# Value projection of an adjacency-masked layer: two products over 512 columns and two over 256 in place of six over 256, with its tiles and the norm matmul moved in the order of work

## The chip, the cores and the metric

The kernel runs on one core of a Trainium2 chip. The metric is the device time of one execution in microseconds (us). In the profile the engines are named PE (TensorE, matmuls), PEld (TensorE's weight loads), DVE (VectorE), ACT (ScalarE), POOL (GpSimd) and SP (the queue that issues transfers).

## The reference

There are 8 batches of 1024 rows with 256 features, float32 throughout. Cut to what matters:

```python
q = einsum('bnd,ed->bne', x, Wq);  k = einsum('bnd,ed->bne', x, Wk);  v = einsum('bnd,ed->bne', x, Wv)
rel = adj.T[None, :, :] * einsum('bnd,bmd->bnm', q, k)
rel = rel / norm(rel, axis=2, keepdims=True)
x = layernorm(x + einsum('bnm,bmd->bnd', rel, v), axis=-1)
```

The kernel folds the weights: scores are x (Wq^T Wk) x^T, and the values are applied last: first Z = rel x, then Z Wv^T. The row norm is applied behind that projection, as a factor per row.

## The kernel before

Each batch is cut into two units of 512 output rows, so there are 16 units (0 to 15, LAST is 15). Float32 accuracy is reached by splitting each operand into a rounded high part and a low remainder, with three products in place of one: high by high, high by low, low by high. A unit consists of eight score tiles of 128 x 512. For a tile PE writes the scores into one of four PSUM banks (`ring`, `scores`), DVE multiplies by the adjacency in place (`mask`), ACT writes the high part (`split_rel`) and the squares (`square`), DVE writes the low part (`rel_split`), and only that releases the bank (`lo_done`). PE then adds the tile to Z in the banks `zt[0]` and `zt[1]` (`rel_x`). Each `scores` and each `rel_x` is six matmuls over 512 columns. In between PE computes two tiles of y for the next unit (`project_y`), which go through the same ring.

When the eight tiles of a unit p have been added to Z, ACT and DVE split Z (`split_zt`, `zt_split`), and PE projects it in four tiles of 128 rows (`finish(p, n)`, n = 0 to 3) during unit u = p + 1. A tile is six matmuls over 256 columns, three for each half of the depth. Two tiles share one PSUM bank: tiles 0 and 1 in `fin[0]`, tiles 2 and 3 in `fin[1]`. The sums of squares go another way: POOL adds the squared tiles (`add_square`), DVE reduces them (`column_sums`, `column_hi`, `column_lo`), and PE sums over partitions by one matmul over 32 columns into the head of `fin[1]` (`norms`). DVE takes its part (`keep_own`, `norm_squares`), and POOL computes the inverse root (`inverse_norm`, a power). DVE then does `xo = fin * rnorm + xo` for each tile (`add_x`, line 910), and the statistics `tile_stats`, `tile_aggr`, `variance`; POOL computes the inverse deviation (`inverse_deviation`), DVE `shift_of`, and ACT normalises (`normalise`). SP stores.

Every engine works through an order written out by hand (`unit`, `last`), in which each instruction waits on semaphores and blocks what stands behind it on its engine. PE's order in `unit` is: scores 0, rel_x 6 of p, scores 1, rel_x 7 of p, scores 2, y tile 0, scores 3, norms of p, rel_x 0, finish 0 and 1, scores 4, rel_x 1, finish 2 and 3, scores 5, rel_x 2, y tile 1, scores 6, rel_x 3, scores 7, rel_x 4, rel_x 5. Unit 15 has its own order (`last`): there Z is formed in two halves of 256 columns (`last_rel_x(m, c)`), and its own projection at the very end uses the ring banks, in the old form. In `last` PE does `last_rel_x(3..7, 0)`, `last_rel_x(3, 1)`, `last_rel_x(4, 1)`, `norms(15)`, `last_rel_x(5..7, 1)` and the four tiles of its own projection. The lines of the waits in question are:

```python
                if n % 2 == 0 and not (at(w, 0) or at(w, LAST)):
                    pe.wait_ge(x_added, w * NT + (n + 2 - NT))
                if n == 2 and not at(w, LAST):
                    pe.wait_ge(own_kept, w + 1)
```

All matmuls are issued by one helper, so they have line 312 in the profile, and names of tiles tell them apart: `ring` with `y_hi` or `y_lo` is a score tile, `ring` with `g_hi` a y tile, `zt` the Z product, `fin` with `wv_hl` the projection, `fin` with `fold` the norm matmul. ACT's high parts have line 542, DVE's low parts line 825, masks line 850.

Of the kernel before, what the change touches and what calls it, by code (L numbers as in the profile page):

```python
# [8 lines left out]
ALU = mybir.AluOpType  # L9
# [3 lines left out]
B, N, D = 8, 1024, 256  # L13
# [70 lines left out]
def build(nc, x, xT, adj, wqk, wvT, out):  # L84
    ctx = ExitStack()
    with ctx:  # L86
# [6 lines left out]
        def sem(name):  # L93
            return ctx.enter_context(nc.semaphore(name))
# [90 lines left out]
        normsq_done = sem("normsq_done")  # L185
        rnorm_done = sem("rnorm_done")

        x_added = sem("x_added")
        stats_done = sem("stats_done")
        aggr_done = sem("aggr_done")  # L190
# [29 lines left out]
        def fin_of(w, n):  # L220
            if at(w, LAST):
                return ring[n][:, 0:D]
            return fin[n // 2][:, (n % 2) * D:(n % 2 + 1) * D]

        def zt_half(t, c):
            return t[:, :, c * D:(c + 1) * D]
# [82 lines left out]
        def _(pe):  # L309
# [136 lines left out]
            def finish(w, n):  # L446
                if at(w, LAST):
                    pe.wait_ge(zt_lo_done, w * KT + (n // 2 + 1))
                elif n == 0:
# [24 lines left out]
            def unit(u, k):  # L474
                p, kp = u - 1, (k - 1) % BODY
                w, kw = u + 1, (k + 1) % BODY
                scores(u, k, 0)
                rel_x(p, kp, 6)
                scores(u, k, 1)
                rel_x(p, kp, 7)  # L480
                scores(u, k, 2)
                project_y(w, kw, 0)
                scores(u, k, 3)
                norms(p)
                rel_x(u, k, 0)
# [12 lines left out]
                rel_x(u, k, 4)  # L498
                rel_x(u, k, 5)

            def last(u, k):
                p, kp = u - 1, (k - 1) % BODY
                scores(u, k, 0)
                rel_x(p, kp, 6)
                scores(u, k, 1)
                rel_x(p, kp, 7)
                scores(u, k, 2)
                scores(u, k, 3)
                scores(u, k, 4)
# [6 lines left out]
                last_rel_x(1, 1)  # L516
                finish(p, 2)
                finish(p, 3)
                scores(u, k, 5)
                last_rel_x(2, 0)  # L520
                last_rel_x(2, 1)
                scores(u, k, 6)
                scores(u, k, 7)
# [183 lines left out]
        def _(pool):  # L707
# [65 lines left out]
            def unit(u, k):  # L773
                odd = k % 2
                add_square(u, k, 1)
                if not odd:
                    split_xn(u, k, 1)
                add_square(u, k, 2)
                if odd:
                    split_xt(u, k, 2)  # L780
# [11 lines left out]
                    split_xn(u, k, 0)  # L792
                else:
                    split_xt(u, k, 1)
                inverse_deviation(u - 1, (k - 1) % BODY, 0, NT, u)
                add_square(u, k, 7)

            def last(u, k):
                for j in (1, 2, 3):
# [23 lines left out]
        def _(dve):  # L823
# [78 lines left out]
            def add_x(w, kw, n):  # L902
                h = kw % 2

                dve.wait_ge(fin_full, w * NT + (n + 1 if at(w, LAST) else n // 2 * 2 + 2))
# [4 lines left out]
                nc.vector.scalar_tensor_tensor(t, fin_of(w, n), rnorm[h][:, n:n + 1], t,  # L910
                                               ALU.mult, ALU.add).then_inc(x_added, 1)

            def tile_stats(w, kw, n):
# [47 lines left out]
            def unit(u, k):  # L961
                p, kp = u - 1, (k - 1) % BODY
                w, kw = u + 1, (k + 1) % BODY
                mask(u, k, 0)
                column_sums(p, kp)
                rel_split(u, k, 0)
                column_hi(p)
# [4 lines left out]
                mask(u, k, 2)  # L972
                zt_split(p, 1)
                rel_split(u, k, 2)
                y_split(w, kw, 0)
                mask(u, k, 3)
                wait_norm(p)
                if not at(u, 1):
                    shift_of(u - 2, k)
                keep_own(p)  # L980
# [9 lines left out]
                add_x(p, kp, 2)  # L990
                tile_aggr(p, kp, 0)
                wait_stats(p, 1)
                add_x(p, kp, 3)
                tile_aggr(p, kp, 1)
                mask(u, k, 5)
                tile_stats(p, kp, 2)
                rel_split(u, k, 5)
                wait_stats(p, 2)
                tile_stats(p, kp, 3)
                tile_aggr(p, kp, 2)  # L1000
                wait_stats(p, 3)
                y_split(w, kw, 1)
                tile_aggr(p, kp, 3)
                mask(u, k, 6)
                variance(p, kp, 0, NT)
                rel_split(u, k, 6)
                mask(u, k, 7)
                rel_split(u, k, 7)

            def last(u, k):  # L1010
                p, kp = u - 1, (k - 1) % BODY
                mask(u, k, 0)
                shift_of(u - 2, k)
                column_sums(p, kp)
                mask(u, k, 1)
                rel_split(u, k, 0)
# [3 lines left out]
                mask(u, k, 2)  # L1020
                rel_split(u, k, 1)
                zt_split(p, 1)
                mask(u, k, 3)
                rel_split(u, k, 2)
                mask(u, k, 4)
# [2 lines left out]
                keep_own(p)  # L1028
                norm_squares(p)
                rel_split(u, k, 4)  # L1030
                for n in (0, 2):
                    add_x(p, kp, n)
                    add_x(p, kp, n + 1)
                    tile_stats(p, kp, n)
                    tile_stats(p, kp, n + 1)
                    wait_stats(p, n + 1)
                    tile_aggr(p, kp, n)
                    tile_aggr(p, kp, n + 1)
                variance(p, kp, 0, NT)
                mask(u, k, 5)  # L1040
                mask(u, k, 6)
                rel_split(u, k, 5)
                mask(u, k, 7)
                rel_split(u, k, 6)
                shift_of(p, kp)
                rel_split(u, k, 7)

                column_sums(u, k)
                column_hi(u)
# [3 lines left out]
                keep_own(u)  # L1053
                norm_squares(u)
                zt_split_half(1)
                add_x(u, k, 0)
                tile_stats(u, k, 0)
                add_x(u, k, 2)
# [6 lines left out]
                add_x(u, k, 3)  # L1065
                tile_stats(u, k, 3)
                last_shift(0, 2)
                wait_stats(u, 3)
# [38 lines left out]
```

## Time and profile before

| | us |
|---|---|
| median of 3 runs (range) | 457.34 (457.03 to 457.54) |
| the profiled execution, its own time | 457.24 |
| its span, first to last instruction | 455.5 |
| PE busy | 447.3 (98%), 2200 matmuls |
| PEld busy | 379.3 (83%) |
| DVE busy | 290.7 (64%), 634 instructions |
| ACT busy | 238.2 (52%) |
| POOL busy | 259.1 (57%) |
| mean granted clock of TensorE | 0.998 of full speed |

The profiled execution took 1.7 us more than its span and 0.1 us less than the median. Busy time of PE says that a matmul was under way; since matmuls overlap in the records (one ends after the next has begun), the time that one takes up in a stream is the distance between starts, not its own duration.

### The profile page before, as it was taken

Reading aid. Unit: us, or ns where it says so; the run is one execution under the profiler, and the core shown is the slowest. Engines: PE = TensorE matmul, PEld = TensorE weight load, DVE = VectorE, ACT = ScalarE, POOL = GpSimd, SP = SyncE. Lnnn points to the kernel's source line nnn. Section 1 sums busy time; section 2 is a strip of 40 time slices with the busy share of each in tenths; the row PEclk is TensorE's granted clock in tenths of the full one; section 3 lists DMA queues with packets and bytes.
Section 4 is the critical chain, followed back from the end, with each engine's and each line's share of the span. In section 5 each row is a group of like instructions: output and inputs, shape, how many; then the busy total and the mean of one; then the engine's idle time right before and its main releaser. Section 6 shows DMA issues by size and latency. Waiting matters only on the chain.

```text
span 455.5 us, 7331 instructions
## 1 busy us (share of the span) xinstructions
PE 447.3 (98%) x2200; PEld 379.3 (83%) x2200; DVE 290.7 (64%) x634; ACT 238.2 (52%) x452; POOL 259.1 (57%) x224
## 2 busy tenths in 40 slices
PE   8999999999999999999999999999999999999994
PEld 7888888888888888888888888888888888888994
DVE  3756666667666666657666576566656676665874
ACT  4745355564554645555465554654556464554643
POOL 5683556645565564755637465574646735564542
PEclk9999999999999999999999999999999999999999
DMA  7930103303042121311213121131302314020012
GB/s 237 412 112 1 48 1 128 104 2 138 3 145 85 47 92 47 138 46 53 85 46 138 46 92 46 63 122 46 128 10 92 98 40 138 1 87 7 22 71 93
DMA packets 11251, 37.72 MB, mean 83 GB/s; under 512 B 1248, under 2 KB 1760, under 8 KB 11232
## 3 DMA queue, kind: packets, MB, share of 16 engines
q1 hardware_dynamic: 11088, 37.36, 23.4%
q8 instruction: 9, 0.15, 0.1%
q10 hardware_dynamic: 144, 0.13, 0.1%
q14 instruction: 10, 0.08, 0.1%
HBM read 29.10 MB, written 8.39 MB: 82 GB/s over the span
## 4 chain that ended last, share of the span: by engine, by line
PE 97%; DMA 1%; DVE 0%; issue 0%; SPq 0%; POOLq 0%; POOL 0%; ACT 0%
PE ring L312 49%; PE zt L312 39%; PE fin L312 9%; DMA raw<-xT 1%; SPq L255 0%; POOLq L86 0%; POOL rstd L735 0%; ACT xo L694 0%; DVE xo L910 0%; DVE xt_hi L839 0%; DVE stats L920 0%; DVE meanvar L926 0%; DVE var_eps L930 0%; DVE shift L942 0%
## 5 line engine op out<-in xcount | busy, mean ns | idle before, releaser
L743 POOL TENSOR_TENSOR sqsum<-sqsum,sq 128x512 f32<-128x512 f32 x112 | 145.7, 1301 | 146.0 <-ACT sq L598 145.7
L542 ACT ACTIVATE rel_hi<-ring 128x512 fp32r<-128x512 f32 x128 | 76.8, 600 | 200.1 <-DVE ring L850 199.9
L825 DVE TENSOR_TENSOR rel_lo<-ring,rel_hi 128x512 fp32r<-128x512 f32 x128 | 88.5, 691 | 105.7 <-ACT sq L598 101.7
L312 PE MATMUL zt<-rel_hi,xn_hi 128*128 128x512 f32 (+1 forms) x272 | 103.9, 382 | 0.0
L312 PE MATMUL zt<-rel_hi,xn_lo 128*128 128x512 f32 (+1 forms) x272 | 102.6, 377 | 0.0
L312 PE MATMUL zt<-rel_lo,xn_hi 128*128 128x512 f32 (+1 forms) x272 | 102.6, 377 | 0.0
L850 DVE TENSOR_TENSOR ring<-ring,adj_sb 128x512 f32<-128x512 f32 x128 | 88.3, 690 | 20.1 <-PE ring L312 19.4
L312 PE MATMUL ring<-y_hi,xt_hi 128*128 128x512 f32 x256 | 100.0, 391 | 0.0
L312 PE MATMUL ring<-y_lo,xt_hi 128*128 128x512 f32 x256 | 100.0, 390 | 0.0
L312 PE MATMUL ring<-y_hi,xt_lo 128*128 128x512 f32 x256 | 99.6, 389 | 0.0
L598 ACT ACTIVATE sq<-ring 128x512 f32<-128x512 f32 x112 | 66.5, 594 | 0.0
L312 PEld LDWEIGHTS zt<-rel_hi,xn_hi 128*128 128x128 f32 x272 | 51.2, 188 | 9.7
L312 PEld LDWEIGHTS zt<-rel_hi,xn_lo 128*128 128x128 f32 x272 | 51.1, 188 | 9.5
L312 PEld LDWEIGHTS zt<-rel_lo,xn_hi 128*128 128x128 f32 x272 | 51.2, 188 | 9.0
L312 PEld LDWEIGHTS ring<-y_hi,xt_lo 128*128 128x128 f32 x256 | 48.1, 188 | 10.2
L312 PEld LDWEIGHTS ring<-y_hi,xt_hi 128*128 128x128 f32 x256 | 48.2, 188 | 9.1
L312 PEld LDWEIGHTS ring<-y_lo,xt_hi 128*128 128x128 f32 x256 | 48.2, 188 | 8.9
L312 PE MATMUL fin<-wv_hl,zt_hi 128*128 128x256 f32 x240 | 44.1, 281 | 0.0
L312 PEld LDWEIGHTS fin<-wv_hl,zt_hi 128*128 128x128 f32 x240 | 39.1, 190 | 2.4
L910 DVE SCALAR_TENSOR_TENSOR xo<-fin,rnorm,xo 128x256 f32<-128x256 f32 x60 | 26.9, 471 | 18.8 <-POOL rnorm L730 12.1
L758 POOL TENSOR_TENSOR xn_lo<-raw,xn_hi 128x512 fp32r<-128x512 f32 x28 | 36.3, 1296 | 0.0
L750 POOL TENSOR_TENSOR xt_lo<-raw,xt_hi 128x512 fp32r<-128x512 f32 x28 | 36.3, 1296 | 0.0
(66 smaller groups left out, 482.5 us busy)
## 6 DMA issues: line engine op xcount, KB each, us to landing
xo<-x SPq DMA_DIRECT2D x16, 512.0 KB, 3.3
out<-xo SPq DMA_DIRECT2D x15, 512.0 KB, 2.6
raw<-xT SPq DMA_DIRECT2D x14, 512.0 KB, 3.4
raw<-x SPq DMA_DIRECT2D x14, 512.0 KB, 3.3
adj_sb<-adj SPq DMA_DIRECT2D x8, 512.0 KB, 8.0
raw<-xT SPq DMA_DIRECT2D x4, 256.0 KB, 5.1
wqk_sb<-wqk SPq DMA_DIRECT2D x2, 256.0 KB, 2.8
out<-xo SPq DMA_DIRECT2D x3, 128.0 KB, 1.9
```

What stands on the lines that cost most here:

```text
L312: return nc.tensor.matmul(o, l, r, start=start, stop=stop, skip_group_check=shared)
L542: return nc.scalar.activation(dst, src, ACT.Copy)
L598: nc.scalar.activation(dst[:, :], ring[s_bank(u, k, j)][:, :], ACT.Square).then_inc(squared, 1)
L743: nc.gpsimd.tensor_tensor(sqsum[h][:, :], sqsum[h][:, :], sq[(ADDS * h + j - 1) % 2][:, :], ALU.add).then_inc(added, 1)
L750: nc.gpsimd.tensor_tensor(xt_piece(xt_lo[nb], i), raw_xt(i), xt_piece(xt_hi[nb], i).bitcast(F32), ALU.subtract).then_inc(xt_lo_done, 1)
L758: nc.gpsimd.tensor_tensor(xn_piece(xn_lo, i), raw_xn(u, i), xn_piece(xn_hi, i).bitcast(F32), ALU.subtract).then_inc(xn_lo_done, 1)
L825: return nc.vector.tensor_tensor(dst, src, hi.bitcast(F32), ALU.subtract)
L850: nc.vector.tensor_tensor(t, t, adj_sb[:, j, (k % 2) * HALF:(k % 2 + 1) * HALF], ALU.mult).then_inc(masked, 1)
L910: nc.vector.scalar_tensor_tensor(t, fin_of(w, n), rnorm[h][:, n:n + 1], t, ALU.mult, ALU.add).then_inc(x_added, 1)
```

## The change

The projection of units 0 to 14 is computed with the high and the low part of the weights side by side as one operand of 512 columns: for each half of the depth one matmul of the high part of Z over 512 columns (which gives the main product in columns 0 to 255 and the product with the low weights in columns 256 to 511), and one of the low part of Z over 256 columns. A tile now fills a whole bank, `fin[n % 2]`, and DVE adds it up in two instructions, `add_main` and `add_cross`. PE waits at finish 1 for `keep_own`, at finish 2 for the cross add of tile 0, at finish 3 for that of tile 1. `norms` goes in front of y tile 0; finish 0 and 1 go behind scores 4, finish 2 behind rel_x 2, finish 3 behind rel_x 3. The aggregation and variance of a unit's last tile go to the head of the unit after next, and POOL's `inverse_deviation` with them. `last` is rearranged on DVE and POOL. The projection of unit 15 keeps its form.

```diff
-                if n % 2 == 0 and not (at(w, 0) or at(w, LAST)):
-                    pe.wait_ge(x_added, w * NT + (n + 2 - NT))
-                if n == 2 and not at(w, LAST):
+                if n == 1:
                     pe.wait_ge(own_kept, w + 1)
+                if n >= 2:
+                    pe.wait_ge(x_added, w * NT + (n - 1))
                 n_ = slice(n * P, (n + 1) * P)
-                o = fin_of(w, n)
+                w_ = [wv_hl[:, d, :, :].rearrange("p h e -> p (h e)") for d in range(KT)]
+                mm(fin[n % 2][:, :], zt_hi[:, 0, n_], w_[0], True, False)
                 for d in range(KT):
-                    mm(o, zt_hi[:, d, n_], wv_hl[:, d, 0, :], d == 0, False)
-                    mm(o, zt_hi[:, d, n_], wv_hl[:, d, 1, :], False, False)
-                    last = mm(o, zt_lo[:, d, n_], wv_hl[:, d, 0, :], False, d == KT - 1)
+                    mm(fin_of(w, n), zt_lo[:, d, n_], wv_hl[:, d, 0, :], False, False)
+                last = mm(fin[n % 2][:, :], zt_hi[:, 1, n_], w_[1], False, True)
                 last.then_inc(fin_full, 1)
...
                 scores(u, k, 2)
+                norms(p)
                 project_y(w, kw, 0)
                 scores(u, k, 3)
-                norms(p)
                 rel_x(u, k, 0)
+                scores(u, k, 4)
                 finish(p, 0)
                 finish(p, 1)
-                scores(u, k, 4)
                 rel_x(u, k, 1)
-                finish(p, 2)
-                finish(p, 3)
                 scores(u, k, 5)
                 rel_x(u, k, 2)
+                finish(p, 2)
                 project_y(w, kw, 1)
                 scores(u, k, 6)
                 rel_x(u, k, 3)
+                finish(p, 3)
                 scores(u, k, 7)
...
```

DVE, in the head and the middle of `unit`:

```diff
+                if not at(u, 1):
+                    wait_stats(u - 2, 3)
                 mask(u, k, 0)
+                if not at(u, 1):
+                    tile_aggr(u - 2, k, 3)
+                    variance(u - 2, k, 0, NT)
                 column_sums(p, kp)
...
                 rel_split(u, k, 3)
-                norm_squares(p)
-                add_x(p, kp, 0)
-                add_x(p, kp, 1)
                 mask(u, k, 4)
+                add_main(p, kp, 0)
+                add_main(p, kp, 1)
+                rel_split(u, k, 4)
+                add_cross(p, kp, 0)
+                add_cross(p, kp, 1)
+                mask(u, k, 5)
                 tile_stats(p, kp, 0)
-                rel_split(u, k, 4)
+                rel_split(u, k, 5)
...
```

POOL in `unit` has `inverse_deviation(u - 2, ...)` behind `add_square(u, k, 1)` where it had `inverse_deviation(u - 1, ...)` ahead of `add_square(u, k, 7)`. In `last`, POOL and then DVE:

```diff
-                inverse_norm(u - 1, (k - 1) % BODY)
-                add_square(u, k, 4)
+                inverse_norm(u - 1, (k - 1) % BODY)
+                for j in (4, 5, 6, 7):
+                    add_square(u, k, j)
                 inverse_deviation(u - 1, (k - 1) % BODY, 0, NT, u)
-                for j in (5, 6, 7):
-                    add_square(u, k, j)
                 inverse_norm(u, k)
...
+                rel_split(u, k, 5)
+                mask(u, k, 6)
+                add_main(p, kp, 3)
+                add_cross(p, kp, 3)
+                tile_stats(p, kp, 2)
+                tile_stats(p, kp, 3)
+                wait_stats(p, 3)
+                mask(u, k, 7)
+                tile_aggr(p, kp, 2)
+                tile_aggr(p, kp, 3)
                 variance(p, kp, 0, NT)
...
                 rel_split(u, k, 6)
+                rel_split(u, k, 7)
                 shift_of(p, kp)
-                rel_split(u, k, 7)
```

Behind these, unchanged, DVE does `column_sums(u, k)`, `column_hi(u)`, `column_lo(u)`.

## Rows read from the trace of the kernel before

**Rows 1.** The page, part 4: the chain that ended last, by engine and line.
```profile
PE 97%; DMA 1%; DVE 0%; issue 0%; SPq 0%; POOLq 0%; POOL 0%; ACT 0%
PE ring L312 49%; PE zt L312 39%; PE fin L312 9%; DMA raw<-xT 1%; SPq L255 0%; POOLq L86 0%; POOL rstd L735 0%; ACT xo L694 0%; DVE xo L910 0%; DVE xt_hi L839 0%; DVE stats L920 0%; DVE meanvar L926 0%; DVE var_eps L930 0%; DVE shift L942 0%
```

**Rows 2.** The chain in order of time, one unit: start, length, engine, tile, instructions.
```profile
202.84 4.08 PE ring L312 x18
206.92 0.01 PE fin L312
206.93 1.49 PE zt L312 x6
208.42 1.42 PE fin L312 x12
209.84 1.39 PE ring L312 x6
211.23 1.36 PE zt L312 x6
212.59 1.43 PE fin L312 x12
214.02 1.39 PE ring L312 x6
```

**Rows 3.** Timeline of PE, same unit: start us, duration us, instruction.
```profile
197.23 0.39 PE L312 MATMUL ring<-y_hi,xt_hi 128*128 128x512 f32 x1
...
206.75 0.18 PE L312 MATMUL fin<-colsum_hl,fold 128*128 128x32 f32 x1
206.78 0.48 PE L312 MATMUL zt<-rel_hi,xn_hi 128*128 128x512 f32 x1
...
224.77 0.39 PE L312 MATMUL ring<-y_hi,xt_hi 128*128 128x512 f32 x1
```

**Rows 4.** Timeline of the weight loads (PEld) behind the norm matmul, same unit.
```profile
206.76 0.19 PEld L312 LDWEIGHTS zt<-rel_hi,xn_hi 128*128 128x128 f32 x1
206.87 0.19 PEld L312 LDWEIGHTS zt<-rel_lo,xn_hi 128*128 128x128 f32 x1
```

**Rows 5.** Timeline of DVE, same unit; in brackets the idle time before, and its releaser.
```profile
199.80 0.71 DVE L875 TRANSPOSE_TENSOR_REDUCE colsum<-sqsum 128x16 f32<-128x512 f32 x1 [0.31 <-POOL sqsum L743]
200.72 0.69 DVE L825 TENSOR_TENSOR rel_lo<-ring,rel_hi 128x512 fp32r<-128x512 f32 x1 [0.20 <-ACT sqsum L598]
...
202.12 0.17 DVE L825 TENSOR_TENSOR colsum_hl<-colsum,colsum_hl 128x16 fp32r<-128x16 f32 x1
...
205.73 0.68 DVE L825 TENSOR_TENSOR zt_lo<-zt,zt_hi 128x512 fp32r<-128x512 f32 x1
...
208.25 0.69 DVE L850 TENSOR_TENSOR ring<-ring,adj_sb 128x512 f32<-128x512 f32 x1
...
210.16 0.69 DVE L825 TENSOR_TENSOR rel_lo<-ring,rel_hi 128x512 fp32r<-128x512 f32 x1 [0.40 <-ACT sq L598]
```

**Rows 6.** Timeline of ACT, same unit: the normalisation of four tiles.
```profile
209.94 2.07 ACT L616 ACTIVATE xo<-xo,shift,rstd 128x256 f32<-128x256 f32 x4
```

**Rows 7.** Groups of instructions: count, busy us, mean ns, and idle time before them.
```profile
L910 DVE SCALAR_TENSOR_TENSOR xo<-fin,rnorm,xo 128x256 f32<-128x256 f32 x60 | 26.9, 471 | 18.8 <-POOL rnorm L730 12.1 <-issue 6.0 <-PE fin L312 0.7
L735 POOL TENSOR_TENSOR rstd<-var_eps,minus_half 128x4 f32<-128x4 f32 x15 | 15.3, 1022 | 3.4 <-DVE var_eps L930 3.4
```

**Rows 8.** Timeline of PE in unit 15.
```profile
441.20 0.28 PE L312 MATMUL zt<-rel_hi,xn_lo 128*128 128x256 f32 x1
441.32 0.39 PE L312 MATMUL zt<-rel_hi,xn_hi 128*128 128x256 f32 x1
441.54 0.28 PE L312 MATMUL zt<-rel_lo,xn_hi 128*128 128x256 f32 x1
...
443.58 0.18 PE L312 MATMUL fin<-colsum_hl,fold 128*128 128x32 f32 x1
```

**Rows 9.** Timeline of DVE in unit 15.
```profile
438.65 0.70 DVE L850 TENSOR_TENSOR ring<-ring,adj_sb 128x512 f32<-128x512 f32 x1
...
440.57 0.69 DVE L825 TENSOR_TENSOR rel_lo<-ring,rel_hi 128x512 fp32r<-128x512 f32 x1
441.95 0.71 DVE L875 TRANSPOSE_TENSOR_REDUCE colsum<-sqsum 128x16 f32<-128x512 f32 x1 [0.69 <-POOL sqsum L743]
...
442.90 0.18 DVE L825 TENSOR_TENSOR colsum_hl<-colsum,colsum_hl 128x16 fp32r<-128x16 f32 x1
```

**Rows 10.** Timeline of POOL in unit 15.
```profile
435.18 1.02 POOL L735 TENSOR_TENSOR rstd<-var_eps,minus_half 128x4 f32<-128x4 f32 x1 [3.45 <-DVE var_eps L930]
...
439.18 2.73 POOL L743 TENSOR_TENSOR sqsum<-sqsum,sq 128x512 f32<-128x512 f32 x2 [0.99 <-ACT sq L598]
```

More of the change, by code:

```diff
@@ L186, in build @@
         rnorm_done = sem("rnorm_done")
+        main_added = sem("main_added")
         x_added = sem("x_added")
@@ L218, in raw_xn, with fin_of @@
             return raw[i // 2][:, (i % 2) * 2 * D:(i % 2 + 1) * 2 * D].rearrange("p (m d) -> p m d", m=2)
-        def fin_of(w, n):
+        def fin_of(w, n, part=0):
             if at(w, LAST):
                 return ring[n][:, 0:D]
-            return fin[n // 2][:, (n % 2) * D:(n % 2 + 1) * D]
+            return fin[n % 2][:, part * D:(part + 1) * D]
         def zt_half(t, c):
@@ L448, in finish @@
                     pe.wait_ge(zt_lo_done, w * KT + (n // 2 + 1))
-                elif n == 0:
+                    n_ = slice(n * P, (n + 1) * P)
+                    o = fin_of(w, n)
+                    for d in range(KT):
+                        mm(o, zt_hi[:, d, n_], wv_hl[:, d, 0, :], d == 0, False)
+                        mm(o, zt_hi[:, d, n_], wv_hl[:, d, 1, :], False, False)
+                        last = mm(o, zt_lo[:, d, n_], wv_hl[:, d, 0, :], False, d == KT - 1)
+                    last.then_inc(fin_full, 1)
+                    return
+                if n == 0:
                     pe.wait_ge(zt_lo_done, w * KT + KT)
@@ L516, in last @@
                 last_rel_x(1, 1)
+                scores(u, k, 5)
                 finish(p, 2)
-                finish(p, 3)
-                scores(u, k, 5)
                 last_rel_x(2, 0)
@@ L522, in last @@
                 scores(u, k, 6)
+                finish(p, 3)
                 scores(u, k, 7)
@@ L794, in unit @@
                     split_xt(u, k, 1)
-                inverse_deviation(u - 1, (k - 1) % BODY, 0, NT, u)
                 add_square(u, k, 7)
             def last(u, k):
-                for j in (1, 2, 3):
+                add_square(u, k, 1)
+                inverse_deviation(u - 2, k, 0, NT, u - 1)
+                for j in (2, 3):
                     add_square(u, k, j)
                 inverse_norm(u - 1, (k - 1) % BODY)
-                add_square(u, k, 4)
+                for j in (4, 5, 6, 7):
+                    add_square(u, k, j)
                 inverse_deviation(u - 1, (k - 1) % BODY, 0, NT, u)
-                for j in (5, 6, 7):
-                    add_square(u, k, j)
                 inverse_norm(u, k)
@@ L910, in add_x, with add_cross @@
                 nc.vector.scalar_tensor_tensor(t, fin_of(w, n), rnorm[h][:, n:n + 1], t,
+                                               ALU.mult, ALU.add).then_inc(x_added if at(w, LAST) else main_added, 1)
+            def add_cross(w, kw, n):
+                h = kw % 2
+                dve.wait_ge(main_added, w * NT + (n + 1))
+                t = xo[h][:, n, :]
+                nc.vector.scalar_tensor_tensor(t, fin_of(w, n, 1), rnorm[h][:, n:n + 1], t,
                                                ALU.mult, ALU.add).then_inc(x_added, 1)
@@ L963, in unit @@
                 w, kw = u + 1, (k + 1) % BODY
+                if not at(u, 1):
+                    wait_stats(u - 2, 3)
                 mask(u, k, 0)
+                if not at(u, 1):
+                    tile_aggr(u - 2, k, 3)
+                    variance(u - 2, k, 0, NT)
                 column_sums(p, kp)
@@ L974, in unit @@
                 rel_split(u, k, 2)
+                wait_norm(p)
                 y_split(w, kw, 0)
+                keep_own(p)
                 mask(u, k, 3)
-                wait_norm(p)
+                norm_squares(p)
                 if not at(u, 1):
                     shift_of(u - 2, k)
-                keep_own(p)
                 rel_split(u, k, 3)
-                norm_squares(p)
-                add_x(p, kp, 0)
-                add_x(p, kp, 1)
                 mask(u, k, 4)
+                add_main(p, kp, 0)
[4 more added lines that the diff above has]
+                mask(u, k, 5)
                 tile_stats(p, kp, 0)
-                rel_split(u, k, 4)
+                rel_split(u, k, 5)
                 tile_stats(p, kp, 1)
                 wait_stats(p, 0)
-                add_x(p, kp, 2)
+                add_main(p, kp, 2)
                 tile_aggr(p, kp, 0)
                 wait_stats(p, 1)
-                add_x(p, kp, 3)
+                y_split(w, kw, 1)
                 tile_aggr(p, kp, 1)
-                mask(u, k, 5)
+                add_cross(p, kp, 2)
+                mask(u, k, 6)
                 tile_stats(p, kp, 2)
-                rel_split(u, k, 5)
+                rel_split(u, k, 6)
                 wait_stats(p, 2)
-                tile_stats(p, kp, 3)
[L1000 to L1007, printed above, removed]
-                rel_split(u, k, 7)
+                mask(u, k, 7)
[3 more added lines that the diff above has]
+                rel_split(u, k, 7)
+                tile_stats(p, kp, 3)
             def last(u, k):
                 p, kp = u - 1, (k - 1) % BODY
+                wait_stats(u - 2, 3)
                 mask(u, k, 0)
-                shift_of(u - 2, k)
+                tile_aggr(u - 2, k, 3)
+                variance(u - 2, k, 0, NT)
                 column_sums(p, kp)
@@ L1022, in last @@
                 zt_split(p, 1)
+                shift_of(u - 2, k)
                 mask(u, k, 3)
@@ L1030, in last @@
                 rel_split(u, k, 4)
[L1031 to L1038, printed above, removed]
+                add_main(p, kp, 0)
+                add_main(p, kp, 1)
+                add_cross(p, kp, 0)
+                add_cross(p, kp, 1)
+                tile_stats(p, kp, 0)
+                tile_stats(p, kp, 1)
+                wait_stats(p, 1)
+                mask(u, k, 5)
+                tile_aggr(p, kp, 0)
+                tile_aggr(p, kp, 1)
+                add_main(p, kp, 2)
+                add_cross(p, kp, 2)
+                rel_split(u, k, 5)
+                mask(u, k, 6)
+                add_main(p, kp, 3)
+                add_cross(p, kp, 3)
+                tile_stats(p, kp, 2)
+                tile_stats(p, kp, 3)
+                wait_stats(p, 3)
+                mask(u, k, 7)
+                tile_aggr(p, kp, 2)
+                tile_aggr(p, kp, 3)
                 variance(p, kp, 0, NT)
[L1040 to L1043, printed above, removed]
                 rel_split(u, k, 6)
+                rel_split(u, k, 7)
                 shift_of(p, kp)
-                rel_split(u, k, 7)
                 column_sums(u, k)
@@ L1055, in last @@
                 zt_split_half(1)
-                add_x(u, k, 0)
+                add_main(u, k, 0)
                 tile_stats(u, k, 0)
-                add_x(u, k, 2)
+                add_main(u, k, 2)
                 tile_stats(u, k, 1)
```

7 lines of the change are left out of this document (4 added, 3 removed).

## The prediction

> **What bounds the kernel now.** I read the chain that ended last first: 97% of it is PE, nearly all in score tiles, Z products and projection [rows 1]. So inside the loop only PE's own stream counts, and another engine matters only where it makes PE wait. Next comes the same chain in order of time over one unit [rows 2], where each group has a length and no wait stands between them. The unit begins at 197.23 and the next at 224.77: its period is 27.54 us [rows 3]. A Z product, six matmuls over 512 columns, takes 1.36 us, or 0.2267 each; twelve over 256 columns take 1.42 or 1.43 us, so 0.119 each [rows 2]. Two smaller things: the six matmuls that follow a group of projection tiles take 1.39 us, not 1.36, and the norm matmul and the Z product behind it together 1.50 us, 0.14 more than the product alone [rows 2]. Last I read the other engines in that unit [rows 5, 6], and unit 15 apart [rows 8 to 10], because it has an order of its own.
>
> **The change part by part.**
>
> **Fewer matmuls, same columns.** A tile has 6 x 256 = 1536 columns before and 2 x 512 + 2 x 256 = 1536 after. What is saved is only the cost that doesn't grow with columns. From 0.2267 and 0.119 [rows 2] a matmul takes 0.011 us plus 0.42 ns a column, and two fewer a tile save about 0.02 us: before 1.425 / 2 = 0.712, after 2 x 0.2267 + 2 x 0.119 = 0.691. Four tiles save 0.09 us a unit. This is the whole gain in the loop; halving the number of products with the high part is not halving their time. Against it stand the slightly slow matmuls: before there are two groups of projection a unit, with 2 x 0.03 us of slow followers; after there are three (tiles 0 and 1, tile 2, tile 3). I don't know what makes the followers slow. If it comes with every group, the unit loses 0.03 more, and with the 512-column products inside the tiles slowed likewise 0.04 more, net about 0.05 a unit; if it comes only behind a 256-column matmul next to the boundary (a tile now ends with a 512-column one), the 0.06 goes too and the unit saves 0.15. I take 0.07, near the first since its price is read at every boundary of rows 2. Over the 14 units that run `unit` that is 1.0 us, with ends of 0.3 and 2.1.
>
> A weighing against the Trainium skill: the rows give 11 ns a matmul beside its columns [rows 2]. The page TensorE: Matmul & The Clock Gate, section Back-to-back issue gap, gives N / 2.4 + 2.5 ns instead, by which two fewer matmuls save 5 ns a tile and the loop only 56 tiles x 5 ns = 0.3 us. The same page, section LDWEIGHTS, gives a load 128 / 1.2 = 107 ns, and the loads start 0.11 us apart where the short norm matmul lets them [rows 4]. By that the two 256-column products that remain can't run closer than they do, and the trace agrees.
>
> **Norm matmul.** It moves from 206.75 to 206.75 - 1.36 (scores 3) - 1.36 (y tile) = 204.03. Its input, the second part of the column sums, is ready at 202.12 + 0.17 = 202.29 [rows 5], 1.7 us ahead. It costs 0.14 us in either place: nothing gained or lost.
>
> **DVE at the head of a unit.** One aggregation and the variance (some 0.3 us with the wait between them) come ahead of the column sums. DVE idles 0.31 and 0.20 us there [rows 5], which covers them. If that cover were gone, the split of Z would be late: its second half ends at 206.41 [rows 5] and the Z product needs it at 206.78 [rows 3], so another 0.37 us stands behind. Cost: nothing.
>
> **The new waits of PE, worked for this unit.** Counted from its start, PE does scores 0, rel_x 6, scores 1, rel_x 7, scores 2 (6.80), norm (6.95), y tile (8.31), scores 3 (9.67), rel_x 0 (11.03), scores 4 (12.39), finish 0 and 1 (13.77), rel_x 1, scores 5 and rel_x 2 (17.85), then finish 2. Finish 1 needs `keep_own`, which DVE does right ahead of mask 3; mask 3 was at 208.25 - 197.23 = 11.02 [rows 5] and stays, so 13.08 is met by two us. Finish 2 needs the first cross add. DVE: mask 3 to 11.7, its low part 12.93 to 13.6 as before [rows 5], mask 4 from 13.5 to 14.2, two main adds of 0.47 [rows 7] to 15.0. The low part of tile 4 needs ACT, which normalises four tiles for 2.07 us from 12.71 [rows 6] and so begins tile 4 at 14.8 and ends its squares at 15.9; low part to 16.5, cross add to 17.0. PE asks at 17.85: 0.85 us of slack. Finish 3 asks at 22.6 for the second cross add, long done. The ring's banks come free over an us ahead of each score tile. Queued behind those waits on PE are y tile 1 and scores 6, for which DVE waits. The added DVE work is four adds of 0.47 = 1.9 us a unit against an idle share of 36%; POOL's power of 1.02 us [rows 7] only changes its place. Cost in the loop: nothing, from 0 to what the slower rival below says; it can't be below nothing since PE waited for nothing there.
>
> **Unit 15.** Here the new order lengthens a path that had little slack. Before, POOL did the power for unit 14 at 435.18, when it was idle, and its last two square additions from 439.18 to 441.91 [rows 10]; the column sums followed at 441.95 and their second part ended at 443.08 [rows 9], 0.50 us ahead of the norm matmul at 443.58 [rows 8]. Now POOL does that power behind its last addition, and DVE has `shift_of(14)`, which waits for that power, ahead of `column_sums(15)`. So the column sums wait for the addition, the power (1.02) and the shift (0.15). Besides, mask 7 now stands behind the adds and statistics of tile 3 of unit 14: fin 3 ends at about 437.05, main add 437.25, cross add 437.8 to 438.25, two statistics to 438.9, so mask 7 moves from 438.65 [rows 9] to 438.95, and squares, addition and low part by 0.3 with it. Low part 7 ended at 441.26 [rows 9], and PE already waited 0.1 us for it (441.32 to 441.54 is 0.22 where 0.12 is usual [rows 8]); so PE is now 0.3 late there, and reaches the norm matmul at 443.88. The sums: 443.08 + 0.3 + 1.0 (power) + 0.15 (shift), less some hundredths, gives 444.45. PE waits 0.57 more: the end moves by 0.3 + 0.55 = 0.85 us. Everything behind it (three Z products, the projection, the tail) hangs on PE and moves along. Ends: 0.4 if masks come as early as before, 1.3 if `keep_own` is also late for finish 1 and the shift waits longer. The tail itself is untouched.
>
> **Sum.** Against the profiled execution: 457.24 - 1.0 + 0.85 = 457.1 us, which is 0.2 below the median of 457.34.
>
> **The rivals.**
>
> **The slow followers vanish.** For it: the last matmul of a tile is now a 512-column one, and among those alone the distance is 0.2267 [rows 2]. Against: after the norm matmul too a whole product is slow, so the neighbour isn't the whole matter. Saving 2.1, loss 0.85: 456.0 us. If instead unit 15 loses only 0.4 and the loop saves 1.4, it is 456.2. Together 0.27.
>
> **No gain per matmul.** If the two 256-column products that remain in a tile, each now beside wide ones, took 0.129 us and not 0.119, the tile would be back at 0.712 and the saving nothing: 457.24 + 0.85 = 458.1 us, still within 0.2%. For it: the columns are the same, and six products over 512 columns do stretch from 1.36 to 1.39 near narrow ones [rows 2]. Against: 11 ns a matmul fit both widths [rows 2]. Chance 0.10. By the page's 2.5 ns a matmul (the Trainium skill, as above) it would be 457.8 us, an estimate.
>
> **Slower: PE waits at finish 2 for the first cross add.** The place is unit for unit the same, since the order is fixed. It decides if DVE or ACT are over 0.85 us later than worked out: for it, the chain is long (mask 4, main adds, ACT behind 2.07 us of normalising, low part 4, cross add) and any of it may slip; DVE idled 12.1 us over 10 waits for POOL's norm ahead of these adds [rows 7]. Against: each duration is from a row, and the idle times of ACT absorb. Price: each 0.1 us beyond the slack is 14 x 0.1 = 1.4 us; at 0.1 beyond, 457.1 + 1.4 = 458.5 us, at 0.3 beyond 461.3. Chance 0.18.
>
> **How the numbers follow.** About 0.2%, or 0.91 us, is what a measurement of this kernel can tell from no change. Forecast 457.1 with 0.45; followers or a mild unit 15, faster, 0.27; no gain per matmul, same, 0.10; stall in the loop, slower, 0.18. So faster 0.27, same 0.55, slower 0.18. Range 455.8 to 458.6: it reaches below the fastest case and takes in the start of the slower one, and leaves out the rest of it.
>
> **What would show it.** Right: no idle time of PE at `fin` in the loop, a unit period of 27.4 to 27.5, projection tiles of 0.69 us; in unit 15 a gap ahead of the norm matmul of about 0.5 us, with DVE's column sums behind POOL's power. Wrong: a gap ahead of finish 2; a period below 27.39 (the followers); the norm matmul of unit 15 unhindered. The forecast fails if the DVE adds, which now read whole banks, take other than 0.47 us, or if the parts of a tile are slow among each other.

## The result, and the profile after

| | before | after |
|---|---|---|
| median of 7 runs, us (range) | 457.08 (456.77 to 457.54) | 458.21 (457.88 to 458.73) |
| ratio, 95% interval | | 1.0024 (1.0014 to 1.0034) |
| profiled execution, its own time, us | 457.24 | 457.88 |
| its span, us | 455.5 | 456.2 |
| PE busy, us; matmuls | 447.3; 2200 | 446.5; 2080 |
| DVE busy, us; instructions | 290.7; 634 | 315.3; 694 |

The change makes the kernel 1.13 us slower, a little over the 0.2% that was set as the least difference to be told. The forecast was 457.1 us and no change.

The loop first. This is the chain in order of time over one unit of the changed kernel, which answers to [rows 2]; its columns are start us, length us, engine, tile and number of instructions.

```profile
203.21 0.02 PE fin L315
203.22 2.86 PE ring L315 x12
206.09 1.36 PE zt L315 x6
207.45 1.36 PE ring L315 x6
208.81 1.39 PE fin L315 x8
210.20 1.36 PE zt L315 x6
211.56 1.36 PE ring L315 x6
212.92 1.36 PE zt L315 x6
214.28 0.69 PE fin L315 x4
214.97 2.74 PE ring L315 x12
217.72 1.36 PE zt L315 x6
219.07 0.69 PE fin L315 x4
219.77 1.38 PE ring L315 x6
```

Four tiles of projection take 1.39 + 0.69 + 0.69 = 2.77 us where they took 2.85 in [rows 2], and no wait stands between the groups. From norm matmul to norm matmul the unit's period is 27.46 us (10 of 13 such distances in the loop; three are 27.47 to 27.49); before it was 27.53 or 27.54 everywhere. Over the 14 units that run `unit` that is 0.96 us less.

So the time was lost outside the loop. These are the three longest waits of PE in the changed kernel (who waited, for what, us in total, times, longest). The view lists two more, of 0.4 and 0.3 us, both in the first 7 us of the program. Before, PE had none in unit 15 that this view lists.

```profile
PE ring L315 <- DVE own_sum L841: 1.1, 1, 1.1
PE fin L315 <- DVE own_sum L905: 1.0, 1, 1.0
PE fin L315 <- DVE colsum_hl L838: 0.5, 1, 0.5
```

The first stands at the start of the program and was there before. The other two are in unit 15. `own_sum` is `keep_own(14)`, for which finish 1 waits; `colsum_hl` is the second part of the column sums of unit 15, for which its norm matmul waits. PE's timeline in unit 15, which answers to [rows 8]:

```profile
415.97 0.39 PE L315 MATMUL ring<-y_hi,xt_hi 128*128 128x512 f32 x1
...
427.50 0.40 PE L315 MATMUL fin<-wv_hl,zt_hi 128*128 128x512 f32 x1
428.86 0.50 PE L315 MATMUL fin<-wv_hl,zt_hi 128*128 128x512 f32 x1 [0.96 <-DVE own_sum L905]
...
441.00 0.28 PE L315 MATMUL zt<-rel_hi,xn_lo 128*128 128x256 f32 x1
441.26 0.38 PE L315 MATMUL zt<-rel_hi,xn_hi 128*128 128x256 f32 x1
...
443.39 0.28 PE L315 MATMUL zt<-rel_hi,xn_lo 128*128 128x256 f32 x1
444.14 0.26 PE L315 MATMUL fin<-colsum_hl,fold 128*128 128x32 f32 x1 [0.47 <-DVE colsum_hl L838]
```

A measure that doesn't depend on when the program got going is the distance from the first score matmul of unit 15 (415.97) to its norm matmul (444.14): 28.17 us here. Before, unit 15 began at 417.50 in the trace and its norm matmul stood at 443.58 [rows 8]: 26.08 us.

```profile
417.50 0.39 PE L312 MATMUL ring<-y_hi,xt_hi 128*128 128x512 f32 x1
```

I call this the stretch of unit 15. It has grown by 2.09 us. From the norm matmul of unit 15 to the end of the span it is 12.01 us after and 11.94 before, another 0.07. So the traces give 2.09 + 0.07 - 0.96 = 1.20 us, near the 1.13 between the medians. (The two spans are only 0.7 apart, because in this profile the first score came at 12.42 us and before at 12.99.)

What made `keep_own(14)` late is in DVE's timeline (in brackets idle time before, and its releaser), with the rows of POOL below it.

```profile
424.17 0.68 DVE L838 TENSOR_TENSOR zt_lo<-zt,zt_hi 128x512 fp32r<-128x512 f32 x1
424.93 1.25 DVE L955 SCALAR_TENSOR_TENSOR shift<-meanvar,rstd 128x4 f32<-128x4 f32 x1
426.10 0.69 DVE L863 TENSOR_TENSOR ring<-ring,adj_sb 128x512 f32<-128x512 f32 x1
...
428.62 0.18 DVE L905 COPY_PREDICATED own_sum<-own_quad,fin 128x32 f32<-128x32 uint32 x1
```

```profile
423.88 1.01 POOL L746 TENSOR_TENSOR rstd<-var_eps,minus_half 128x4 f32<-128x4 f32 x1
424.88 1.29 POOL L754 TENSOR_TENSOR sqsum<-sqsum,sq 128x512 f32<-128x512 f32 x1
```

`shift_of(13)` handles 128 x 4 elements, and 8 of the 15 shifts in this trace took 0.15 or 0.16 us. This one took 1.25 us: it began 0.05 us behind POOL's square addition and ended with it, 0.02 us later. Mask 3 and all behind it, up to `keep_own`, came 1.3 us later after the start of the unit than before the change. The other six are in the loop, one in every second unit: each took 0.62 or 0.63 us and ended 0.02 us behind POOL's `xt_lo`. In the unit shown above the shift ended at 208.67 and `xt_lo` at 208.66. There it costs PE nothing, since no wait of PE hangs on it.

```profile
208.05 0.62 DVE L955 SCALAR_TENSOR_TENSOR shift<-meanvar,rstd 128x4 f32<-128x4 f32 x1
```

```profile
207.36 1.30 POOL L761 TENSOR_TENSOR xt_lo<-raw,xt_hi 128x512 fp32r<-128x512 f32 x1
```

The other wait came as forecast, by POOL's power and the shift in front of the column sums; these rows answer to [rows 9] and [rows 10].

```profile
438.60 0.70 DVE L863 TENSOR_TENSOR ring<-ring,adj_sb 128x512 f32<-128x512 f32 x1
...
442.79 0.16 DVE L955 SCALAR_TENSOR_TENSOR shift<-meanvar,rstd 128x4 f32<-128x4 f32 x1 [1.58 <-POOL rstd L746]
442.87 0.70 DVE L888 TRANSPOSE_TENSOR_REDUCE colsum<-sqsum 128x16 f32<-128x512 f32 x1
```

### The profile page after: what moved, and what is told of

Same layout as the page of the kernel before. It is cut to its first block, busy times and chain, and to the rows that moved or that the text cites. A ratio compares the mean times of both kernels' runs of the same rounds, so it can differ in the third digit from the quotient of the medians.

```text
span 456.2 us, 7120 instructions
## 1 busy us (share of the span) xinstructions
PE 446.5 (98%) x2080; PEld 372.5 (82%) x2080; DVE 315.3 (69%) x694; ACT 238.3 (52%) x452; POOL 259.0 (57%) x224
## 4 chain that ended last, share of the span: by engine, by line
PE 94%; DVE 2%; POOL 1%; ACT 1%; issue 1%; DMA 1%; POOLq 0%
PE ring L315 48%; PE zt L315 37%; PE fin L315 10%; DVE ring L863 1%; POOL rstd L746 1%; DMA wqk_sb<-wqk 1%; POOL sqsum L754 1%; ACT rel_hi L553 0%; DVE stats L939 0%; ACT sq L609 0%; DVE xo L922 0%; POOLq L86 0%; DVE colsum L888 0%; DVE rel_lo L838 0%; ACT xo L705 0%
## 5 line engine op out<-in xcount | busy, mean ns | idle before, releaser
L315 PE MATMUL fin<-wv_hl,zt_hi 128*128 128x512 f32 x120 | 45.1, 394 | 1.0 <-DVE own_sum L905 1.0
L627 ACT ACTIVATE xo<-xo,shift,rstd 128x256 f32<-128x256 f32 x60 | 31.1, 596 | 0.1
```

What stands on the lines that cost most here:

```text
L315: return nc.tensor.matmul(o, l, r, start=start, stop=stop, skip_group_check=shared)
L627: nc.scalar.activation(t, t, ACT.Identity, bias=shift[kw % 2][:, n:n + 1], scale=rstd[kw % 2][:, n:n + 1]).then_inc(normalised, 1)
```

## The experiments

My theory behind the result: the loop gains 0.96 us by the width of its products, and unit 15 loses 2.09 by two waits of PE and a late mask 7, the first wait through a collision of DVE with POOL. The rivals: `keep_own` is late by the mere amount of DVE's work; the gain in the loop comes from the order; something else costs as well.

**First shift of unit 15 out of the way (e1_shift13_later).**

```diff
                 zt_split(p, 1)
-                shift_of(u - 2, k)
                 mask(u, k, 3)
...
                 keep_own(p)
                 norm_squares(p)
+                shift_of(u - 2, k)
                 rel_split(u, k, 4)
```

> The changed kernel with one edit in unit 15: DVE's shift_of(13) goes from ahead of mask 3 to behind norm_squares. Measured from the first score matmul of unit 15 to its norm matmul: 26.1 us before the change, 28.2 after. Theory (the shift in front of keep_own delays the own part of the norms by 1.1 to 1.3 us, and PE waits for that at finish 1): the 1.0 us gap of PE ahead of finish 1 goes, and the stretch falls to 26.9 or 27.0. Rival (keep_own is late through the other DVE work put into unit 15, the shift only stands there): the gap stays above 0.5 us and the stretch above 27.6. Nothing of the computation is left out.

Measured: the gap ahead of finish 1 is gone, and the stretch is 26.94 us, 1.23 less. One run took 457.45 us, only 0.76 less than the median of the changed kernel, because its first score came at 13.24 us and not at 12.42. The amount of DVE's work is the same in both kernels, so that rival falls: it was the place of the shift. At its new place the shift again ended with an addition of POOL, after 0.36 us, and no wait of PE followed from it.

**POOL made to wait instead, DVE untouched (e2_pool_waits_shift13).**

```diff
                 inverse_deviation(u - 2, k, 0, NT, u - 1)
+                pool.wait_ge(shift_done, u - 1)
                 for j in (2, 3):
                     add_square(u, k, j)
```

> The changed kernel with one edit in unit 15: POOL waits for shift_of(13) before it begins the square addition 2; DVE's order is untouched. In the changed kernel the shift (128 x 4) took 1.25 us, beginning within 0.05 us of POOL's addition (1.29 us) and ending with it. Theory (the DVE instruction reads two operands from SBUF and can't run while a POOL instruction holds the port): the shift takes 0.15 to 0.25 us, mask 3 comes 1.0 us earlier, PE's gap ahead of finish 1 falls from 1.0 to 0.3 or less, and the stretch from first score to norm matmul of unit 15 falls from 28.2 to 27.1 to 27.3 us. Rival (the shift is slow by itself there, through the wait for POOL's power or the strided operand): it still takes over 1 us and the stretch stays at 28.2.

Measured: the stretch is 27.09 us, 1.08 less; one run took 457.44 us (first score at 13.10). DVE's and POOL's timelines of this kernel:

```profile
425.60 0.17 DVE L956 SCALAR_TENSOR_TENSOR shift<-meanvar,rstd 128x4 f32<-128x4 f32 x1
425.68 0.69 DVE L864 TENSOR_TENSOR ring<-ring,adj_sb 128x512 f32<-128x512 f32 x1
```

```profile
425.84 1.30 POOL L754 TENSOR_TENSOR sqsum<-sqsum,sq 128x512 f32<-128x512 f32 x1 [0.28 <-DVE shift L956]
```

The same instruction at the same place of DVE's order takes 0.17 us once POOL is quiet. The wait for POOL's power itself is nearly nothing: the shift begins 0.16 us later than a neighbour right behind it would. So of the 1.23 us, 1.08 are the collision, and 0.15 the wait for the power and the shift's own time.

**Both shifts of unit 15 moved (e4_both_shifts)**, the second one behind the column sums:

```diff
-                shift_of(p, kp)
-
                 column_sums(u, k)
                 column_hi(u)
                 column_lo(u)
+                shift_of(p, kp)
```

> The changed kernel with both shifts of unit 15 moved on DVE: shift_of(13) behind norm_squares, shift_of(14) behind column_lo(15). Theory (the loop saves 1.05 us and all the loss is in unit 15, by two waits of PE, 1.26 and 0.63 us): both gaps go, the stretch from first score to norm matmul of unit 15 is 26.2 to 26.5 us, and the median is 0.7 to 1.0 us below the kernel before, a ratio of 0.998. Rival (something in the loop or at the start also costs, hidden in the single profile by a first transfer that landed 0.5 us earlier): the median is at most 0.3 us below the kernel before.

Measured: stretch 26.33 us, no wait of PE in unit 15 in the view of waits; median 456.42 us (11 runs) against 457.21 for the kernel before beside it, ratio 0.9988 (0.9979 to 0.9997). The second shift was worth 26.94 - 26.33 = 0.61 us. The traces account for 0.96 us saved in the loop less 0.25 still left in the stretch (26.33 against 26.08), which is 0.71; the medians are 0.79 apart, the ratio stands for 0.55. The rival, a further loss in the loop or at the start, is not excluded by this ratio alone, whose interval is 0.1 to 1.0 us below the kernel before, where the rival has at most 0.3. A later kernel of this list (e5_both_mask7), with an interval of 0.8 to 1.7 us below, leaves it no room.

**The width alone undone (e6_six_narrow)**, in the new order:

```diff
-                mm(fin[n % 2][:, :], zt_hi[:, 0, n_], w_[0], True, False)
                 for d in range(KT):
-                    mm(fin_of(w, n), zt_lo[:, d, n_], wv_hl[:, d, 0, :], False, False)
-                last = mm(fin[n % 2][:, :], zt_hi[:, 1, n_], w_[1], False, True)
+                    mm(fin_of(w, n), zt_hi[:, d, n_], wv_hl[:, d, 0, :], d == 0, False, True)
+                    mm(fin_of(w, n, 1), zt_hi[:, d, n_], wv_hl[:, d, 1, :], False, d == KT - 1, True)
+                    last = mm(fin_of(w, n), zt_lo[:, d, n_], wv_hl[:, d, 0, :], False, d == KT - 1, True)
```

> The changed kernel with the products of the projection in six matmuls over 256 columns again, in the new order, banks and adds: only the width is undone. Theory (each matmul costs 10 to 11 ns beside its columns, so the width is what saves in the loop): the unit period goes from 27.46 to 27.54 to 27.57 us and the median is 1.2 to 1.6 us above the changed kernel's 458.2. Rival (the order saves, not the width: the norm matmul's place and the single tiles): the period stays at 27.46 to 27.48 and the median within 0.3 of 458.2.

Measured: period 27.58 us in most units (27.58 to 27.61), stretch 28.23, median 460.20 us (5 runs), ratio to the kernel before 1.0068 (1.0054 to 1.0083). The width is worth 0.12 us a unit, more than I expected, and the order costs 27.58 - 27.53 = 0.05 us. Its chain over one unit, up to the second y tile:

```profile
209.49 1.43 PE fin L315 x12
210.92 1.39 PE zt L315 x6
212.31 1.36 PE ring L315 x6
213.67 1.36 PE zt L315 x6
215.03 0.71 PE fin L315 x6
215.74 2.75 PE ring L315 x12
```

The projection is 0.08 us a unit longer than with wide products. The followers add another 0.03 behind the pair: the six matmuls of rel_x take 1.39 behind narrow products and 1.36 behind wide ones. The median moved by 2.0 us between the two sets of runs; 14 x 0.12 = 1.7 and 0.05 in the stretch account for nearly all of it.

**The cross adds of the loop moved back on DVE**, to ask what finish 2's wait costs. First behind mask 5 only (e7a_cross_behind_mask5):

```diff
-                add_cross(p, kp, 0)
-                add_cross(p, kp, 1)
                 mask(u, k, 5)
+                add_cross(p, kp, 0)
+                add_cross(p, kp, 1)
                 tile_stats(p, kp, 0)
```

> The changed kernel with the same two cross adds moved only behind mask 5 in the loop, 0.6 us later. Theory (the slack of 0.85 us is real): the first cross add ends 0.2 us ahead of finish 2, the period stays at 27.46 and the time within noise of 458.2 us. Rival (the slack is smaller than the records show): the period grows, by 0.1 or more.

Measured: period 27.53 to 27.59 us, 0.09 up, and one run at 459.59 us. Expected was no change, so this missed: my slack was too large. PE's weight loads and matmuls and DVE at that place of this kernel say why.

```profile
214.69 0.19 PEld L315 LDWEIGHTS zt<-rel_hi,xn_lo 128*128 128x128 f32 x1
215.11 0.19 PEld L315 LDWEIGHTS fin<-wv_hl,zt_hi 128*128 128x128 f32 x1 [0.24 <-DVE xo L929]
```

```profile
214.91 0.39 PE L315 MATMUL zt<-rel_hi,xn_lo 128*128 128x512 f32 x1
215.14 0.47 PE L315 MATMUL fin<-wv_hl,zt_hi 128*128 128x512 f32 x1
215.45 0.40 PE L315 MATMUL fin<-wv_hl,zt_lo 128*128 128x256 f32 x2
```

```profile
213.98 0.70 DVE L863 TENSOR_TENSOR ring<-ring,adj_sb 128x512 f32<-128x512 f32 x1
214.59 0.87 DVE L929 SCALAR_TENSOR_TENSOR xo<-fin,rnorm,xo 128x256 f32<-128x256 f32 x2
```

The first product of finish 2 starts on time by the record, 0.23 us after its neighbour, but its successor comes 0.31 us after it, where 0.23 is usual. The load of its weights stood behind the wait and came at 215.11; undisturbed, a load starts together with the matmul ahead, which is 214.91. So what the wait must not pass is the start of the load, 0.23 us before the matmul. Besides, the adds came 0.77 us later against the norm matmul, not 0.6, because mask 5 itself had to wait for PE's scores.

Then behind the low part of tile 5 (e7_cross_late):

```diff
-                add_cross(p, kp, 0)
-                add_cross(p, kp, 1)
                 mask(u, k, 5)
-                tile_stats(p, kp, 0)
                 rel_split(u, k, 5)
+                add_cross(p, kp, 0)
+                add_cross(p, kp, 1)
+                tile_stats(p, kp, 0)
```

> The changed kernel with the two cross adds of tiles 0 and 1 moved on DVE behind the low part of tile 5, in the loop only (unit 15 as it is). It asks what finish 2's wait costs once its slack is gone; in the changed kernel the first cross add ends 0.85 us before finish 2 starts. Theory (a wait that ends late costs its excess in every unit, without growing from unit to unit): the first cross add ends about 1.7 us after finish 2 could start, the unit period goes from 27.46 to 29.1 to 29.5 us, and the time is 481 to 487 us. Rival (the excess is made good elsewhere in the unit, since other engines have idle time): the period stays below 28.5.

Measured: period 29.46 to 29.51 us, one run at 486.78 us. PE waited 24.3 us in 14 waits for the add, 1.74 each.

```profile
PE fin L315 <- DVE xo L929: 24.3, 14, 1.7
```

The period grew by 2.02 us, 0.27 more than the wait that the view shows. Of that, 0.16 is how the wait is recorded: it counts from the recorded end of the matmul ahead, which lasts 0.39 us where the next one would start after 0.23. The other 0.11 is a real restart, since the second product came 0.34 us behind the first and not 0.23. Nothing was made good, though DVE is 66% busy here: PE is the bound, and what it waits is lost.

**Mask 7 and low part 6 of unit 15 ahead of unit 14's last statistics (e5_both_mask7)**, on top of both shifts:

```diff
+                mask(u, k, 7)
+                rel_split(u, k, 6)
                 tile_stats(p, kp, 2)
                 tile_stats(p, kp, 3)
+                rel_split(u, k, 7)
                 wait_stats(p, 3)
-                mask(u, k, 7)
                 tile_aggr(p, kp, 2)
                 tile_aggr(p, kp, 3)
                 variance(p, kp, 0, NT)
-                rel_split(u, k, 6)
-                rel_split(u, k, 7)
```

> The kernel with both shifts of unit 15 moved, and besides in unit 15 on DVE: mask 7 and low part 6 ahead of the statistics of tiles 2 and 3 of unit 14, low part 7 behind them, and aggregation and variance last. Theory (the third piece of the loss is that low parts 6 and 7 are late for PE, by 0.07 and 0.14 us): the stretch from first score to norm matmul of unit 15 falls from 26.33 to 26.1 to 26.2 us, the median by 0.1 to 0.2 us, which the rounds can hardly tell. Rival (PE is late there for its own reasons): the stretch stays at 26.33.

Measured: stretch 26.01 us, 0.32 less and a little more than expected, and the small gaps ahead of the last Z products are gone; median 456.05 us (9 runs) against 457.35 for the kernel before, ratio 0.9973 (0.9963 to 0.9982). The stretch is now 0.07 us below the 26.08 of the kernel before, as the projection of unit 14, with its wide products, lies in it too.

**Finish 3 directly behind finish 2 (e8_pair)**, on top of that:

```diff
                 finish(p, 2)
+                finish(p, 3)
                 project_y(w, kw, 1)
                 scores(u, k, 6)
                 rel_x(u, k, 3)
-                finish(p, 3)
```

> As the kernel before in this list (both shifts, mask 7), with finish 3 directly behind finish 2 in the loop, so that there are two groups of projection in a unit and not three. Theory (each group leaves 0.02 to 0.03 us of slightly slow matmuls behind it, and the second cross add is done in time): the period falls from 27.46 to 27.43 or 27.44 us, the median by 0.3 us to about 1.2 us below the kernel before the change. Rival (finish 3 now waits for the second cross add of tile 1): the period is at or above 27.46, with a gap of PE ahead of finish 3.

Measured: period 27.43 us (27.43 to 27.45), no wait of PE in the loop; median 455.63 us (5 runs), ratio to the kernel before 0.9963 (0.9949 to 0.9976). This version beats both kernels. Its chain around the pair:

```profile
213.53 1.36 PE zt L315 x6
214.88 1.39 PE fin L315 x8
216.27 2.72 PE ring L315 x12
```

A pair takes 1.39 us and leaves nothing slow behind it (2.72), while two single tiles take 0.69 each and leave 2.74 and 1.38 for 2.72 and 1.36: 0.03 us a unit for the third group.

## Why the prediction failed

The measured 458.21 us lies inside the range of 455.8 to 458.6, but the change made the kernel slower by 0.24% where I had forecast 457.1 and no difference. Slower had a chance of 0.18, and all of that by a mechanism that didn't occur.

**Fewer matmuls, same columns: held.** Forecast 0.07 us a unit and 1.0 in all; measured 0.07 and 0.96. That the sum came out so near was in part luck, as the parts inside it were off and cancelled: the width was worth 0.12 a unit and not 0.09, since followers of wide products are less slow, and the new order cost 0.05 (e6_six_narrow against the two kernels). The third group's price of 0.03, forecast from [rows 2], is what e8_pair took back.

The runs bear out the 11 ns a matmul of the rows: with eight matmuls fewer a unit the projection is 0.08 us shorter than in e6_six_narrow, 10 ns each. The Trainium skill (TensorE: Matmul & The Clock Gate, section Back-to-back issue gap) gives N / 2.4 + 2.5 ns for the gap of an isolated matmul, by which the loop would have saved an estimated 0.3 us; here the measurement decides.

**Norm matmul, DVE at the head of a unit: no wait there**, as said. But it was not quite free: the norm matmul and the twelve products behind it take 0.02 + 2.86 us, 0.16 more than the 2.72 of the twelve, where the forecast had 0.14 in either place. The move was never tried alone, so its share in the 0.05 us of the new order stays open.

**New waits of PE in the loop: none, as worked out, but with less room than I said.** I gave finish 2 a slack of 0.85 us. In the changed kernel the pair of cross adds started 9.75 us after the norm matmul (212.80 less 203.05) and finish 2's first product at 11.07, so with 0.47 for the first add it is 0.85 to the matmul; but 0.62 to the load of its weights at 213.90, which waits too. e7a_cross_behind_mask5 used that up, and paid 0.09 us a unit.

**Unit 15: this is the step that failed.** Forecast 0.85 us, measured 2.09. Its two parts that I worked out were near: mask 7 and the low parts 0.3 (measured 0.32 by e5_both_mask7), the norm matmul behind power and shift 0.55 (measured 0.61 by e4_both_shifts, and the 0.07 behind the norm matmul went with it: 11.93 us there, where "the tail itself is untouched" was forecast). Missing was the term of `keep_own(14)`. I wrote that `keep_own` "right ahead of mask 3" has two us of room, and that was for the loop; for `last`, where it stands behind low part 3 and finish 1 comes 0.7 us behind finish 0, I had it only in the upper end ("if `keep_own` is also late for finish 1"), 1.3, and gave the shift ahead of it no price. It was worth 1.23 us (e1_shift13_later), of which 1.08 by a stall of DVE behind POOL (e2_pool_waits_shift13). The three losses, less the 0.07 that wide products save in this unit too, are the measured growth: 1.23 + 0.61 + 0.32 - 0.07 = 2.09 us.

Could it be seen beforehand? For the most part. In `last` finish 1's new wait looks at an instruction that ended at 429.0 before and was now wanted near 429.2, with a shift put in front of it that waits for a POOL instruction which had also moved. And that was the room to the matmul. To the load of its weights there was next to none: in e4_both_shifts `keep_own` ends 11.51 us after the start of the unit, the load could have started at 11.53, and it started at 11.56. So what came ahead of `keep_own` was paid nearly in full, and the wait deserved its own sum.

The stall stood in the trace of before too. There 7 of the 15 shifts were slow: six in the loop took 0.82 or 0.83 us, and `shift_of(14)`, in unit 15, took 0.65, each ending 0.02 us behind an instruction of POOL. I had priced the shift at 0.15. This is DVE's row of unit 15 before the change:

```profile
439.85 0.65 DVE L936 SCALAR_TENSOR_TENSOR shift<-meanvar,rstd 128x4 f32<-128x4 f32 x1
```

The Trainium skill has the rule (SBUF — State Buffer, section Who interferes with whom): a DVE instruction with two inputs in SBUF contends with a GpSimd instruction that reads SBUF, and whichever is second is blocked until the first is done. The traces agree: 1.25 and 0.62 us, each ending within 0.02 us of POOL's instruction, and 0.17 with POOL held back. In the trace of the changed kernel DVE's low part at 440.52, one of whose operands is in PSUM, took its usual 0.69 us beside a square addition of POOL. With the 1.08 us that e2_pool_waits_shift13 measured for the stall, the forecast for unit 15 would have been an estimated 0.85 + 1.1 = 1.95 us.

**The rivals.** The slow followers did not vanish: the loop would have saved 2.1. "No gain per matmul" falls by e6_six_narrow. The slower rival named finish 2 in the loop; the wait that was added at finish 1 decided, in the one unit that has another order. Its mechanism was right in kind (e7_cross_late shows its price: 2.02 us, 14 times), in the wrong place.

What stays open: why matmuls are slightly slow (0.229 to 0.236 us from start to start in place of 0.2267) for about five instructions behind a group of narrow ones, and for about nine behind a norm matmul. No run here tells the cause, only how much it is worth.

## What to carry to other kernels

When the loop is bound by one engine and a change adds waits to it, work out each wait in the first and last iterations too where these are written out apart from the loop, from their own rows: there the order differs, and here the one unit out of fifteen that has an order of its own lost twice what the other fourteen gained. Take the room of a wait to the start of the weight load, not of the matmul. Ahead of an instruction for which the bounding engine waits, put no DVE instruction with two operands in SBUF while POOL is in a long one, however few elements it has, and look at the longest duration of a group of instructions beside its median.

## What was not expected of the hardware

- A DVE instruction on 128 x 4 elements with both operands in SBUF took 1.25 us beside a POOL addition of 1.29, and 0.17 with POOL quiet.
- One with a single operand in SBUF seems to be held up too: in e5_both_mask7 and e8_pair the `variance` of unit 15 took 0.41 us in place of 0.17 and ended 0.03 us behind POOL's addition. No run tests this one.
- A wait of PE costs more than the length that is recorded for it: with 1.74 us of waiting the period had grown by 2.02. 0.16 of the difference is the recorded end of the matmul ahead, and 0.11 the restart (0.34 us from the first product to the second, 228.73 to 229.07 in e7_cross_late, where 0.23 is usual).
- A wait that delays only the weight load shows as no idle time of the matmul: in e7a_cross_behind_mask5 the product began on time by the record, and 0.08 us appeared behind it.
